# Expanding eleven pairs ahead in pass one, and making the low one-hots at mid-visit in pass three of a two-layer graph network

## The chip, the cores and the metric

The kernel runs on one core of a Trainium2 chip. The metric is the device time of one execution in microseconds; for the kernel before it is the median of three runs. One of the executions was taken with the hardware profiler; every duration below is from it. The engines are named as in the profile: PE is TensorE (PEld its weight loads), DVE is VectorE, ACT is ScalarE, POOL is GpSimd, SP is SyncE.

## The reference

A graph of 3125 nodes with 256 features and 103125 edges, which are sorted by target node, goes through two layers. The first is attention with 8 heads over the edges, a projection, and a two-layer network; the second is additive attention with a softmax over the edges of each source node. Cut to what matters:

```
def layer0(feat, src, dst, ...):
    q, k, v = projections of feat, 8 heads of 32
    score = clip(sum(q[dst] * k[src]) / sqrt(32), -10, 10)      # per edge and head
    alpha = softmax of score over the edges of each dst
    wv = segment_sum(alpha * v[src], dst)
    x = feat + wv @ Wp.T + bp
    return x + gelu(layernorm(x) @ W1.T + b1) @ W2.T + b2

def layer1(feature, src, dst, ...):
    z = leaky_relu(proj_s[src] + proj_t[dst], 0.2)
    e = z @ W_attn.T                                            # one number per edge
    alpha = exp(e - m[src]) / segment_sum(exp(e - m[src]), src)[src]
    agg = segment_sum(feature[src] * alpha, dst)
    return agg @ W_fc.T + b_fc

x = layernorm(x + layer0(x, ...)); x = layernorm(x + layer1(x, ...))
```

## The kernel before

Edges lie in tiles of 128. A visit takes 30 tiles, 15 pairs of tiles, and a window of at most 125 target nodes; 27 visits cover the graph. After a stage that makes q, k, v for all nodes come three edge passes, with the node network of layer 0 between the first and the second. Gathers of source rows are indirect DMAs that GpSimd issues, one per tile. Rows of the window's nodes are spread over edges, and edges are summed into nodes, by matmuls with one-hot matrices.

**Pass one (layer 0).** For each pair TensorE expands the window's q rows over the pair's edges (`expand`, L957) into one of five PSUM banks (`FLIGHT`), DVE multiplies them with the gathered k rows (`products`, L1566), which frees the bank, reduces, clips, and makes the messages (`messages`, L1582); TensorE sums the messages into nodes (`sum_pair`, L969). The order of TensorE is written out in `visits`: the sum of pair p, then the expansion of pair p + `AHEAD`, which is 9, with the first `AHEAD` expansions ahead of the loop. In DVE's order a step p holds the clipping of p+3, the products of p+6, the scores of p+4 and the messages of p. ScalarE makes the node one-hots that an expansion needs and the edge one-hots that a sum needs. GpSimd issues the gather of pair p when the messages of the visit before have freed its place and the expansion of p-5 is done (`expansions_seen`).

**Pass two (layer 1, scores and denominators)** is not touched.

**Pass three (layer 1, sums).** In each visit v DVE makes 30 one-hot matrices that carry the edge weights (`weighted`, L1983): those of pairs 0 to 7 (`EARLY` is 8), then adds the late sums of the visit before (`late_added`, L2003), then those of pairs 8 to 14. It then prepares the weights of the next visit. `low_onehots` (L1918) turns a row of low parts of the source numbers, spread to all partitions by a DMA, into one-hots; `high_onehots` (L1925) does it for high parts; `output` finishes the nodes of visit v-1 (L1952 to L1967); `reciprocals` (L1935, L1937) takes the denominators of the next visit's edges out of the look-up's result; the early sums are copied (L1997), and the next visit begins. TensorE sums pair after pair (`sum_rows`, L1139), with the transposed and projected output of visit v-1 after pairs 3 and 6, and the look-up of the next visit's denominators (`look`, L1147, 18 small matmuls that need the low one-hots) after pair 9. Six of the 15 pairs are gathered, nine are read back as three streams from DRAM.

SyncE issues pass three's other transfers in one order. In visit v: indices and streams of the next visit, part by part, the last stream behind the last sum of visit v (`slots_free`, L735); then, behind the low one-hots of v+1, the low rows of visit v+2 (`low_rows`, L739, 576 KB); then the store of an output and a load of node features (L755, L747). The lines that matter:

```
stream(after, c)                              # c = 2: waits for the last sum of visit v
...
sp.wait_ge(low_hot, v + 2)
low_rows(after)                               # for visit v + 2, read by DVE in visit v + 1
```

The functions that the change touches and their callers:

Of the kernel before, what the change touches and what calls it, by code (L numbers as in the profile page):

```python
# [35 lines left out]
PAIRS = G // 2  # L36
SLOTS = S // 2
FLIGHT = 5
AHEAD = 9
LEAD = 5  # L40
RING = 3
R = 2 * RING
# [27 lines left out]
def build(nc, io):  # L70

    ctx = ExitStack()
    with ctx:
# [309 lines left out]
        def visit_value(eng, field, v):  # L383

            row, top = FIELDS[field]
            return eng.value_load(vtab[0:1, bass.ds(v + row * VISITS, 1)], min_val=0, max_val=top)
# [68 lines left out]
        EARLY = (PAIRS + 1) // 2  # L455
# [453 lines left out]
        def _(pe):  # L909
# [34 lines left out]
            def expand(L, width, parity, v, p):  # L944

                if p == 0:
                    pe.wait_ge(node_in[L], v * 16 + 16)
                if p % RING == 0:
                    pe.wait_ge(hot_t[L], v * HALVES + p // RING + 2)

                if L == 0:
                    pe.wait_ge(mul1, v * PAIRS + p + 1)
                else:
                    pe.wait_ge(slots_free[1], v * PAIRS + p + 1 + PAIRS - RING)
                for i in (0, 1):
                    into = px[:, p % FLIGHT, i * C:i * C + width] if L == 0 else px[:, 2 * (p % RING) + i, 0:width]
                    mm = pe.matmul(into, hots_t[:, 2 * p + i, :], flat(visit_rows[:, bass.ds(parity, 1), 0:width]), start=True, stop=True)  # L957
                mm.then_inc(expd[L], 1)

            def sum_pair(v, p, earlier):  # L960
                pe.wait_ge(hot[0], v * PAIRS + p + 4)
                pe.wait_ge(slots_free[0], v * PAIRS + p + 1 + PAIRS)
                if p == 0:
                    pe.wait_ge(opened, v + 1)
                if p == EARLY and earlier is not None:
                    pe.wait_ge(nd, earlier * ND + NDS["acc"])
                into = pa if p < EARLY else px[:, FLIGHT]
                for i, j in enumerate(flight(p)):
                    mm = pe.matmul(into[:, 0:C + H], onehot[:, j, :], sums_in[:, 2 * (p % FLIGHT) + i, :], start=(p % EARLY == 0 and i == 0), stop=True,  # L969
                                   skip_group_check=True)  # L970
                mm.then_inc(summed, 1)
# [24 lines left out]
            def visits(v, earlier=None, last=False):  # L996

                parity, = value()
                for p in range(PAIRS):
                    if not last and p + AHEAD == PAIRS:  # L1000
                        fetch(v + 1)
                        after, = value()
                    sum_pair(v, p, earlier)
                    if p + AHEAD < PAIRS:
                        expand(0, C, parity, v, p + AHEAD)
                    elif not last:
                        expand(0, C, after, v + 1, p + AHEAD - PAIRS)
                    if earlier is not None and p == 4:
# [8 lines left out]
            parity, = value()  # L1017
            for p in range(AHEAD):
                expand(0, C, parity, 0, p)
# [111 lines left out]
            def sum_rows(v, p):  # L1131
                pe.wait_ge(hot[1], v * PAIRS + p + 1)
                if not streamed(p):
                    pe.wait_ge(gathered_x[p], v * 32 + 32)
                elif p == STREAMED[chunk(p)][0]:
                    pe.wait_ge(x_in[chunk(p)], v * 16 + 16)
                into = pa[:, 0:C] if p < EARLY else late
                for i in (0, 1):
                    mm = pe.matmul(into, weights[:, 2 * p + i, :], x_slots(p)[:, i, :], start=(i == 0 and p % EARLY == 0), stop=True,  # L1139
                                   skip_group_check=True)  # L1140
                mm.then_inc(slots_free[2], 1)

            def look(v):
                pe.wait_ge(low_hot, v + 1)
                for c in range(THIRDS):
                    for j in range(R):
                        mm = pe.matmul(px[:, c, j * 3 * W:(j + 1) * 3 * W], lo_t[:, c, j, :], recip3.rearrange("p a w -> p (a w)"), start=True, stop=True)  # L1147
                mm.then_inc(looked, 1)

            def agg_carried(v):  # L1150
                pe.wait_ge(dgs, v * len(DGS) + DGS["shift"])
                pe.matmul(pa[:, 0:C], shift_hot[:], agg[:, 0:C], start=False, stop=True, skip_group_check=True)

            def out_transposed(w):
                pe.wait_ge(gv, w * GV + GVS["agg"])
                for c in range(KC):
                    mm = pe.transpose(pn[:, c * P:(c + 1) * P], agg[:, c * P:(c + 1) * P], ident[:])
                mm.then_inc(gt, 1)

            def out_projected(w):  # L1160
                pe.wait_ge(ga, w * GA + GAS["aggT"])
                for c in range(KC):
                    mm = pe.matmul(pn[:, C:2 * C], tr[:, 0, c, :], wfc[:, c, :], start=(c == 0), stop=(c == KC - 1))
                mm.then_inc(gt, 1)

            def sums(v, earlier=None):

                for p in range(PAIRS):
                    if p == 0:
                        pe.wait_ge(early_added, v + 1)  # L1170
                    if p == EARLY and earlier is not None:
                        pe.wait_ge(gv, earlier * GV + GVS["agg"])
                    sum_rows(v, p)
                    if earlier is not None and p == 3:
                        out_transposed(earlier)
                        agg_carried(v)
                    if earlier is not None and p == 6:
                        out_projected(earlier)
                    if p == 9:
                        look(v + 1)  # L1180

            pe.wait_ge(ea, 1)
            pe.wait_ge(fv, FVS["recip2"])
            look(0)
            sums(0)
            with pe.Fori(0, total - 1) as u:
                sums(pe.snap(u + 1), u)
# [209 lines left out]
        def _(dve):  # L1397
# [517 lines left out]
            def low_onehots(v):  # L1915

                dve.wait_ge(lo_in, v * 16 + 16)
                dve.tensor_scalar(lo_t.rearrange("p c j e -> p c (j e)"), lo_row, lane, None, ALU.is_equal).then_inc(low_hot, 1)  # L1918
# [50 lines left out]
            def sums(v, earlier=None):  # L1969
                t0 = visit_value(dve, "tile", v)  # L1970
                ex = e_all[:, bass.ds(t0, LOOKED)].rearrange("p (c j) -> p c j", c=THIRDS)
                exs = ex_g[:].rearrange("p (c j) -> p c j", c=THIRDS)
                dve.tensor_scalar(shift_hot[:], iota[:], moved[:, bass.ds(v, 1)], None, ALU.is_equal).then_inc(dgs, 1)
                dve.tensor_scalar(dst_g[:], ndst_f[:, bass.ds(t0, G)], -1.0, n_tab[:, bass.ds(v, 1)], ALU.mult, ALU.subtract).then_inc(dgs, 1)
                dve.tensor_copy(exs[:, 0:2, R:SPAN], ex[:, 0:2, R:SPAN]).then_inc(dgs, 1)
                dve.wait_ge(found_set, v + 1)
                dve.tensor_tensor(exs[:, :, 0:R], ex[:, :, 0:R], found, ALU.mult).then_inc(dgs, 1)
                dve.wait_ge(dgs, v * len(DGS) + len(DGS))

                def weighted(pairs):  # L1980
                    for p in pairs:
                        for j in (2 * p, 2 * p + 1):
                            ins = dve.tensor_scalar(weights[:, j, :], iota_n[:], dst_g[:, j:j + 1], ex_g[:, j:j + 1], ALU.is_equal, ALU.mult)  # L1983
                        ins.then_inc(hot[1], 1)

                weighted(range(EARLY))
                if earlier is not None:
                    late_added(earlier)
                weighted(range(EARLY, PAIRS))
                low_onehots(v + 1)  # L1990
                high_onehots(v + 1)
                if earlier is not None:
                    output(earlier)
                reciprocals(v + 1)

                dve.wait_ge(slots_free[2], v * PAIRS + EARLY + PAIRS)
                dve.tensor_copy(agg[:, 0:C], pa[:, 0:C]).then_inc(early_added, 1)  # L1997

            def late_added(v):

                dve.wait_ge(early_added, v + 2)
                dve.wait_ge(slots_free[2], (v + 1) * PAIRS + PAIRS)
                dve.tensor_tensor(agg[:, 0:C], agg[:, 0:C], late, ALU.add).then_inc(gv, 1)  # L2003
# [10 lines left out]
            with dve.Fori(0, total - 1) as u:  # L2014
                sums(dve.snap(u + 1), u)
# [67 lines left out]
```

## Time and profile before

| | |
|---|---|
| runs, median (lowest to highest) | 3064.75 us (3057.12 to 3076.0) |
| the profiled execution | 3063.25 us |
| its span, first to last instruction | 3061.4 us |
| busy in the span: PE, DVE, ACT, POOL | 74%, 70%, 38%, 65% |
| DMA, mean over the span | 226 GB/s |

A row of a view of waits gives who waited and for whom: us in total, times, longest. A row of a timeline gives the start and the length in us, the engine, the line, the operation, the tiles, the count of like instructions in a row, and in brackets the idle time just ahead and what ended it. Starts are counted from the span's start. Lengths overlap where an engine pipelines, so the pace is read from starts. DMA-issuing instructions are shown on the queue of their engine (SPq).

### The profile page before, as it was taken

The numbers are of one execution on the slowest core, as the hardware profiler recorded it, in microseconds if no ns is written. First come the engines' busy times: TensorE is split into PE (matmuls) and PEld (weight loads), VectorE is DVE, ScalarE is ACT, GpSimd is POOL, SyncE is SP. The second block draws the span as 40 slices with busy tenths as digits, with TensorE's granted clock in tenths as the row PEclk, the third lists the DMA queues.
The fourth block names the chain that finished last, engine by engine and source line by source line (L and its number), as shares of the span: only waits on it lengthen the run. The fifth ranks groups of instructions, "written<-read, shape, count | busy, mean of one in ns | idle before, by whom it ended". The sixth has DMA issues, their size and how long they took to land.

```text
span 3061.4 us, 52711 instructions
## 1 busy us (share of the span) xinstructions
PE 2263.7 (74%) x9841; PEld 1711.4 (56%) x9842; DVE 2149.9 (70%) x6477; ACT 1176.9 (38%) x2751; POOL 1993.9 (65%) x1970
## 2 busy tenths in 40 slices
PE   6677777887777786999656666666556665889888
PEld 3455555665656564777434444444444444777776
DVE  5377777777777777222366666666766667999998
ACT  0266666666666664444322222222222210111111
POOL 0377777777777777500377777777777773666665
PEclk8799999999999998999877777777777776999999
DMA  5677777777777777112488888888888887788786
GB/s 189 207 222 231 230 225 229 229 229 232 230 230 230 231 233 214 59 41 66 137 254 258 257 257 257 257 257 257 259 258 257 258 257 235 264 268 281 263 271 222
DMA packets 358619, 691.82 MB, mean 226 GB/s; under 512 B 77381, under 2 KB 239935, under 8 KB 358570
## 3 DMA queue, kind: packets, MB, share of 16 engines
q0 software_dynamic: 134784, 425.63, 46.8%
q1 hardware_dynamic: 212122, 249.76, 26.2%
q10 hardware_dynamic: 11664, 15.87, 1.5%
q8 instruction: 20, 0.33, 0.0%
q14 instruction: 29, 0.24, 0.0%
HBM read 593.54 MB, written 97.52 MB: 226 GB/s over the span
## 4 chain that ended last, share of the span: by engine, by line
PE 32%; DMA 26%; DVE 16%; issue 14%; POOL 7%; DVEq 2%; SPq 1%; ACT 1%; POOLq 0%; ACTq 0%
PE ps_px L957 12%; DMA sb_w<-narrow_rows,sb_idx 7%; DMA sb_ring<-kv_rows,sb_idx 4%; DMA sb_ring<-proj_rows,sb_idx 4%; DVE sb_room L1983 4%; DMA sb_slots<-kv_rows,sb_idx 3%; PE ps_px L1049 3%; DMA sb_room<-kv_rows,sb_idx 3%; PE ps_pn L1098 3%; PE ps_px L1060 3%; DMA sb_xwm<-kv_rows,sb_idx 2%; POOL sb_ring L827 2%; PE ps_px L969 2%; POOL sb_w L827 2%; DVE sb_score L1572 2%
## 5 line engine op out<-in xcount | busy, mean ns | idle before, releaser
L957 PE MATMUL ps_px<-sb_room 128*128 x3240 | 984.1, 439 | 200.9 <-DVE sb_low_dots L1768 180.5
L957 PEld LDWEIGHTS ps_px<-sb_room 128*128 128x128 f32 x3240 | 675.3, 218 | 393.7 <-DVE sb_low_dots L1768 262.0
L827 POOL DMA_INDIRECT sb_ring<-proj_rows,sb_idx x324 | 312.1, 963 | 326.7 <-PE ps_px L957 238.3
L1225 ACT ACTIVATE sb_room<-sb_bits,sb_nn_tab 128x768 f32<-128x768 int16 x270 | 251.9, 933 | 632.5 <-PE ps_px L957 466.8
L827 POOL DMA_INDIRECT sb_ring<-kv_rows,sb_idx x324 | 327.4, 1010 | 195.4 <-issue 160.7
L827 POOL DMA_INDIRECT sb_w<-narrow_rows,sb_idx x324 | 318.4, 983 | 98.8 <-issue 75.9
L969 PE MATMUL ps_pa<-sb_wide,sb_onehot 128*128 128x264 f32 x864 | 254.2, 418 | 114.6 <-DVE sb_wide L1582 105.2
L969 PE MATMUL ps_px<-sb_wide,sb_onehot 128*128 128x264 f32 x756 | 213.8, 407 | 119.9 <-DVE sb_wide L1582 118.2
L1098 PE MATMUL ps_pn<-sb_room 128*128 128x75 bf16 x810 | 131.1, 311 | 225.3 <-DVE sb_room L1752 225.3
L1237 ACT ACTIVATE sb_bits<-sb_iota_w,sb_ndst_f 128x128 bf16<-128x128 f32 x810 | 276.8, 389 | 13.2 <-ACT sb_iota_w L1258 7.1
L1775 DVE SCALAR_TENSOR_TENSOR sb_prod<-sb_wide,ps_pa 128x256 f32<-128x256 f32 x750 | 280.3, 413 | 0.0
L1572 DVE TENSOR_REDUCE sb_score<-sb_prod 128x16 f32<-128x512 f32 x405 | 273.3, 675 | 0.0
L827 POOL DMA_INDIRECT sb_room<-kv_rows,sb_idx x216 | 223.3, 1034 | 65.8 <-issue 52.7
L969 PEld LDWEIGHTS ps_pa<-sb_wide,sb_onehot 128*128 128x128 f32 x864 | 152.0, 194 | 201.5 <-DVE sb_wide L1582 114.7
L1767 DVE TENSOR_TENSOR sb_wide<-ps_px,sb_w 128x512 f32<-128x512 f32 x162 | 111.3, 687 | 206.0 <-DMA sb_w<-narrow_rows,sb_idx 129.5
L1098 PEld LDWEIGHTS ps_pn<-sb_room 128*128 128x128 bf16 x810 | 107.8, 145 | 263.4 <-DVE sb_room L1752 240.8
L827 POOL DMA_INDIRECT sb_w<-feat_rows,sb_idx x162 | 158.2, 977 | 126.3 <-issue 57.2
L969 PEld LDWEIGHTS ps_px<-sb_wide,sb_onehot 128*128 128x128 f32 x756 | 135.2, 192 | 184.6 <-DVE sb_wide L1582 127.3
L1230 ACT ACTIVATE sb_room<-sb_room 128x768 f32<-128x768 f32 x270 | 220.9, 827 | 0.1
L1983 DVE TENSOR_SCALAR sb_room<-sb_iota_n,sb_dst_g,sb_ex_g 128x128 f32<-128x128 f32 x810 | 214.7, 364 | 1.0
L827 POOL DMA_INDIRECT sb_slots<-kv_rows,sb_idx x162 | 164.8, 1017 | 49.4 <-issue 39.3
L1566 DVE TENSOR_TENSOR sb_prod<-ps_px,sb_ring 128x512 f32<-128x512 f32 x162 | 111.8, 690 | 120.0 <-DMA sb_ring<-kv_rows,sb_idx 116.9
(283 smaller groups left out, 4046.7 us busy)
## 6 DMA issues: line engine op xcount, KB each, us to landing
sb_bits<-dst_short SPq DMA_DIRECT2D x280, 192.0 KB, 4.9
x_edges<-sb_ring SPq DMA_DIRECT2D x54, 768.0 KB, 4.4
sb_slots<-x_edges SPq DMA_DIRECT2D x54, 768.0 KB
x_edges<-sb_slots SPq DMA_DIRECT2D x27, 768.0 KB
sb_w<-x_edges SPq DMA_DIRECT2D x27, 768.0 KB
sb_msg<-lo_rows SPq DMA_DIRECT2D x28, 576.0 KB, 6.9
kv_rows<-sb_slots ACTq DMA_DIRECT2D x25, 256.0 KB, 2.2
sb_ring<-kv_rows,sb_idx POOLq DMA_INDIRECT x324
```

What stands on the lines that cost most here:

```text
L827: pool.indirect_dma_start(out=out[:, i, :], out_offset=None, in_=rows, in_offset=bass.IndirectOffsetOnAxis(ap=idx[:, 2 * p + i:2 * p + i + ...
L957: mm = pe.matmul(into, hots_t[:, 2 * p + i, :], flat(visit_rows[:, bass.ds(parity, 1), 0:width]), start=True, stop=True)
L969: mm = pe.matmul(into[:, 0:C + H], onehot[:, j, :], sums_in[:, 2 * (p % FLIGHT) + i, :], start=(p % EARLY == 0 and i == 0), stop=True, ski ...
L1098: mm = pe.matmul(pn[:, 0:3 * W], lo_hot[:, :, j], hi_ex[:, :, :, j].rearrange("p a n -> p (a n)"), start=False, stop=True, skip_group_chec ...
L1225: act.activation(hots_t[:, half(h), :], drow[:, h], ACT.Abs, bias=nn_tab[:, bass.ds(v, 1)]).then_inc(far[L], 1)
L1230: act.activation(hots_t[:, half(h), :], hots_t[:, half(h), :], ACT.Relu, bias=1.0, scale=-1.0).then_inc(hot_t[L], 1)
L1237: ins = act.activation(away[:, j, :], iota_w[:], ACT.Abs, bias=ndst_f[:, bass.ds(t0 + (2 * p + i), 1)])
L1566: dve.tensor_tensor(prod[:, p % 3].rearrange("p (j c) -> p j c", j=2), px[:, p % FLIGHT, :].rearrange("p (j c) -> p j c", j=2), kv_pairs[p ...
L1572: dve.tensor_reduce(score[:, p % FLIGHT], prod[:, p % 3].rearrange("p (j h d) -> p j h d", j=2, h=H), AX, ALU.add).then_inc(red1, 1)
L1767: dve.tensor_tensor(zbuf[:, pair(p), 0:C], px[:, places(p), 0:C], proj_slots(p)[:, :, 0:C], ALU.add)
L1775: ins = dve.scalar_tensor_tensor(out=prod[:, p % 3, i * C:i * C + C], in0=zbuf[:, 2 * (p % FLIGHT) + i, 0:C], scalar=0.0, in1=attn_high, o ...
L1983: ins = dve.tensor_scalar(weights[:, j, :], iota_n[:], dst_g[:, j:j + 1], ex_g[:, j:j + 1], ALU.is_equal, ALU.mult)
```

## The change

In pass one `AHEAD` is 11: eleven expansions stand ahead of the loop, and behind the sum of pair p the expansion of pair p+11. In pass three `low_onehots(v + 1)` stands between `late_added` and the weights of pairs 8 to 14, and the look-up follows pair 7. What SyncE, GpSimd and ScalarE issue, and in which order, stays.

```diff
-AHEAD = 9
+AHEAD = 11
...
                     if earlier is not None and p == 6:
                         out_projected(earlier)
-                    if p == 9:
+                    if p == EARLY - 1:
                         look(v + 1)
...
                 weighted(range(EARLY))
                 if earlier is not None:
                     late_added(earlier)
+                low_onehots(v + 1)
                 weighted(range(EARLY, PAIRS))
-                low_onehots(v + 1)
                 high_onehots(v + 1)
```

## Rows read from the trace of the kernel before

**Rows 1.** Busy time by stretch, passes one and three: us, engines (instructions), granted clock, DMA

```profile
120.00:1200.00 1080.00, 841.82 (x3416) 632.40 (x3416) 820.35 (x1790) 699.38 (x1955) 825.72 (x810) 0.98 0.78 229
...
2592.00:3054.00 462.00, 412.25 (x2239) 340.33 (x2239) 427.50 (x1244) 84.55 (x106) 304.05 (x308) 1.00 0.80 266
```

**Rows 2.** Waits of GpSimd in pass one, 121 to 1194 us: total, times, longest

```profile
POOL sb_ring L827 <- issue: 160.7, 210, 97.0
...
POOL sb_ring L827 <- PE ps_px L957: 29.3, 96, 0.3
```

**Rows 3.** Waits of DVE in pass one, 120 to 1194 us

```profile
DVE sb_prod L1566 <- DMA sb_ring<-kv_rows,sb_idx: 116.9, 104, 10.8
...
DVE sb_prod L1566 <- PE ps_px L957: 2.1, 3, 1.8
```

**Rows 4.** Timeline of TensorE, the first sum of pass one

```profile
145.61 2.10 PE L969 MATMUL ps_pa<-sb_wide,sb_onehot 128*128 128x264 f32 x4 [8.09 <-issue]
```

**Rows 5.** Timeline of DVE, one visit of pass three

```profile
2805.46 4.19 DVE L1983 TENSOR_SCALAR sb_room<-sb_iota_n,sb_dst_g,sb_ex_g 128x128 f32<-128x128 f32 x16
...
2809.90 3.67 DVE L1983 TENSOR_SCALAR sb_room<-sb_iota_n,sb_dst_g,sb_ex_g 128x128 f32<-128x128 f32 x14
2813.49 0.81 DVE L1918 TENSOR_SCALAR sb_bits<-sb_msg,sb_hn 128x2304 bf16<-128x2304 bf16 x1
...
2822.80 4.25 DVE L1983 TENSOR_SCALAR sb_room<-sb_iota_n,sb_dst_g,sb_ex_g 128x128 f32<-128x128 f32 x16
```

**Rows 6.** Timeline of TensorE, the same visit of pass three

```profile
2806.20 2.85 PE L1139 MATMUL ps_pa<-sb_slots,sb_room 128*128 128x256 f32 x12 [1.62 <-DVE sb_room L1983]
...
2815.06 1.03 PE L1139 MATMUL ps_px<-sb_slots,sb_room 128*128 128x256 f32 x4
...
2816.79 0.78 PE L1147 MATMUL ps_px<-sb_hn,sb_bits 128*128 128x75 bf16 x18
...
2819.21 2.75 PE L1139 MATMUL ps_px<-sb_w,sb_room 128*128 128x256 f32 x12
```

**Rows 7.** Timeline of SyncE's queue, the end of that visit

```profile
2822.22 0.33 SPq L735 DMA_DIRECT2D sb_w<-x_edges  x1
2823.26 0.38 SPq L739 DMA_DIRECT2D sb_msg<-lo_rows  x1
```

**Rows 8.** The line that loads the low rows, L739: its waiters, its landings

```profile
  DVE sb_bits L1918: 5.0, 6
...
DMA to landing us min/median/max: 6.0/6.9/8.3
```

**Rows 9.** The page's DMA issues: count, KB each, median us to landing

```profile
sb_msg<-lo_rows SPq DMA_DIRECT2D x28, 576.0 KB, 6.9
```

**Rows 10.** Waits of TensorE in pass three, 2592 to 3054 us (26 visits)

```profile
PE ps_pa L1139 <- DVE sb_room L1983: 38.4, 30, 2.1
PE ps_px L1139 <- DMA sb_xwm<-feat_rows,sb_idx: 3.5, 6, 0.9
PE ps_pa L1139 <- DMA sb_w<-feat_rows,sb_idx: 3.3, 5, 1.6
```

**Rows 11.** Timeline of TensorE in pass one, around a long wait

```profile
822.84 2.12 PE L969 MATMUL ps_pa<-sb_wide,sb_onehot 128*128 128x264 f32 x4 [3.21 <-DVE sb_wide L1582]
...
826.27 1.05 PE L969 MATMUL ps_pa<-sb_wide,sb_onehot 128*128 128x264 f32 x4
...
828.02 1.05 PE L969 MATMUL ps_pa<-sb_wide,sb_onehot 128*128 128x264 f32 x4
```

**Rows 12.** Busy time by stretch behind that wait (columns as in rows 1)

```profile
822.60:826.00 3.40, 3.16 (x7) 2.52 (x8) 3.40 (x11) 2.37 (x8) 2.79 (x3) 0.51 0.69 195
```

**Rows 13.** Timeline of DVE in pass three: second, third and last visit

```profile
2600.22 0.82 DVE L1918 TENSOR_SCALAR sb_bits<-sb_msg,sb_hn 128x2304 bf16<-128x2304 bf16 x1 [0.56 <-DMA sb_msg<-lo_rows]
...
2609.64 2.65 DVE L1983 TENSOR_SCALAR sb_room<-sb_iota_n,sb_dst_g,sb_ex_g 128x128 f32<-128x128 f32 x10
...
3035.45 4.19 DVE L1983 TENSOR_SCALAR sb_room<-sb_iota_n,sb_dst_g,sb_ex_g 128x128 f32<-128x128 f32 x16
```

## The prediction, made before the changed kernel was run

> **What bounds the kernel now.** I read the stretches first, then for each touched pass the waits, then one visit of pass three in order of time. One execution has three edge passes of 27 visits each. Pass one lasts from about 120 to 1200, pass two from 1495 to 2565, pass three from 2565 to the end. In pass one no compute engine is full (DVE 820 us and PE 842 us busy in 1080 us), while GpSimd issues 810 gathers in it; in pass three from its second visit on DVE is busy 427.5 us of 462 [rows 1].
>
> Pass one is paced by GpSimd. Its 810 gathers are busy for 825.72 us, 1.02 us each [rows 1], and ahead of each there is a gap of 0.30 us (29.3 us over 96 of them [rows 2]): (1.02 + 0.30) x 810 = 1069 us, which is the pass. The waits say the same. Apart from one of 97 us, ahead of the first gather, the longest gap is 0.3 us, and those ascribed to TensorE are as long as those ascribed to nothing [rows 2]. DVE waits for gathers to land (116.9 us for one of four places), for expansions of TensorE 2.1 us in the whole pass [rows 3].
>
> Pass three is paced by DVE. I take one visit in which DVE waits for no transfer: it starts at 2805.46 with the first 16 weights, makes the other 14 from 2809.90, the low one-hots at 2813.49, and the next visit starts at 2822.80 [rows 5]. The period is 17.34 us; mid-visit is 4.44 us after its start. TensorE begins at 2806.20, makes the look-up at 2816.79 and ends its last sums at 2819.21 + 2.75 = 2821.96, that is 16.50 us after DVE's start; its waits for DVE (30 in 26 visits) are almost all at the start of a visit [rows 6, 10].
>
> **Pass one, eleven in place of nine.** Per visit nothing is added: 15 expansions and 15 sums as before, each expansion two steps earlier. The expansion of pair p+11 needs the PSUM bank that the product of pair p+6 frees; DVE makes that product ahead of the messages of p, which the sum of p has waited for already. Its node one-hots stand ahead of that sum's edge one-hots in ScalarE's order. So no wait is added. What is gained is slack for two waiters, and neither is late: DVE lost 2.1 us to expansions [rows 3], GpSimd nothing that shows [rows 2]. At the start the two further expansions fall into TensorE's 8.09 us of idle time ahead of the first sum [rows 4]. I take 0; the bounds are -2 (DVE's whole wait) and +2 us (two expansions uncovered, about 0.9 us each by the step of one sum and one expansion, 1.75 us [rows 11]).
>
> **Pass three, the look-up at pair 7.** The 18 small matmuls keep their length of 0.78 us [rows 6] and change places with two pairs; TensorE's sum is unchanged, 0. They take the place of pair 8, 9.60 us after the visit's start (2815.06 [rows 6]), and need the low one-hots by then, which holds while the stall found below is under 9.6 - 4.44 - 0.8 = 4.3 us (0.8 us is the one-hots' own length [rows 5]).
>
> **Pass three, the low one-hots at mid-visit.** The instruction is as long as before, but it is wanted 3.59 us earlier (2813.49 - 2809.90 [rows 5]), and it waits for a transfer. SyncE issues that transfer (L739) behind the last stream, which waits for the last sum of the visit before: TensorE ends at 2821.96, the stream goes out at 2822.22, the rows at 2823.26 [rows 6, 7]. So it is issued 1.30 us after TensorE's end, 0.46 us after DVE has begun the next visit. From issue to landing it takes 6.0, 6.9 and 8.3 us (least, median, most of 28) [rows 8]. By the median it lands 0.46 + 6.9 = 7.36 us into the visit. Today it is wanted at 8.03 us, and DVE waits for it in 6 visits, 5.0 us together [rows 8]; after the change it is wanted at 4.44 us. DVE stands for 2.92 us. Behind it on DVE are the 14 weights of the second half, the high one-hots, the output, the reciprocals and the next visit's start; TensorE's pairs 8 to 14 wait for the weights, and the next visit for the copied sums.
>
> The stall feeds back. If DVE stands for s, its visit lasts 17.34 + s, while TensorE, which reaches pair 8 only 9.6 us into the visit, still ends 16.50 us after the start. The next transfer is then issued s earlier against the next start, and the next stall is 2.92 - s. Over two visits the stalls sum to 2.92, the mean is half of that, 1.46 us.
>
> TensorE's end is later than 16.50 in many visits. Gathers: it waits for two of them for 3.5 + 3.3 us in 26 visits [rows 10], 0.26 us a visit. Clock: ahead of each visit TensorE idles 1.62 us now [rows 6], at the granted clock 1.00 [rows 1]. With the stall this idle time becomes 1.6 + s, up to 4.5 us. In pass one an idle time of 3.21 us is followed by a stretch with a granted clock of 0.51, the lower of the two levels (1.2 of 2.4 GHz); a sum with its expansion takes 3.43 us from start to start there (822.84 to 826.27) in place of 1.75 (826.27 to 828.02) [rows 11, 12], so one fall costs 1.68 us. Nothing in pass three shows how many visits fall. Bounds are none and every visit (0 and 1.68 us); since s changes between near 0 and near 3, I take every second visit, 0.84 us. TensorE's end is then 16.50 + 0.26 + 0.84 = 17.60, the stalls of two visits sum to 2.92 + 1.10 = 4.02 and the mean stall is 2.01 us.
>
> The sum. The third visit starts at 2609.64 and the 27th at 3035.45, 24 periods [rows 13]: 17.74 us each today. With the stall each is 17.34 + 2.01 = 19.35, so 1.61 us more, for the 25 visits from the third on 40 us. The second visit: there DVE waits until 2600.22 even today [rows 13], since TensorE's end in the first hangs on first gathers; after the change the 14 weights still lie ahead of it then, +3.6 us. Together +43.9 us. The profiled execution took 3063.25 us with a span of 3061.4; the median of the runs is 3064.75, 1.5 us more. 3063.25 + 43.9 = 3107.
>
> A rule of the Trainium skill speaks against part of this: "DMA: Bandwidth & Descriptors", section "Anatomy of one DMA — SWDGE (gpsimd) path", puts a transfer on GpSimd's path at about 2.0 us and its bytes at 436 GB/s, which makes an estimate of 3.4 us for these 576 KB [rows 9]. By that rule the rows would land before mid-visit and there would be no stall; the trace does not agree, its least is 6.0 us [rows 8].
>
> **Rivals.**
> *No stall, not slower.* The transfer lands in time. It has 4.44 - 0.46 = 3.98 us. Then also today's excess of 17.74 - 17.34 = 0.40 us goes: 25 x -0.40 + 3.6 = -6, 3057 us. It decides at a landing of 4.5 us, where the mean stall makes up for what is gained. For it: DVE stalls thin out the traffic, 0.80 of the queues' time now [rows 1]. Against: none of 28 was under 6.0. The rule of the Trainium skill named above would lead here. Chance 0.06.
> *Stall, but the clock holds.* 16.76 for TensorE's end, mean stall 1.59: 25 x 1.19 + 3.6 = 33, 3097 us; without the gather waits too, which a longer visit may hide, a mean stall of 1.46 and 3093. For it: in pass three the clock is 1.00. Chance 0.20.
> *Every visit stalls in full.* If TensorE's end moved along with DVE's second half, the stall would not cancel: 25 x (17.34 + 2.92 - 17.74) + 3.6 = 67, 3130 us. Against it: TensorE goes through pairs 8 to 14 without a wait for DVE, from 2815.06 to 2821.96 [rows 6]. Chance 0.08.
> *GpSimd's gaps ascribed to TensorE are real.* Then eleven ahead gives back up to the 29.3 us of that row [rows 2], and the sum is +15, 3079 us. Against: gaps ascribed to nothing are as long. Chance 0.08.
>
> **How the numbers follow.** The forecast, stalls with some falls of the clock, has 0.58 and gives 3107; its own range is 3093 to 3125 (no fall and no gather wait, or a fall in every visit: mean stall 2.43, 25 x 2.03 + 3.6 = 54, 3117, with slower landings above that). A landing of 6.0 in place of 6.9 takes 0.45 us off each visit, 11 us: 3093 - 11 = 3082 is the lower end. Falls in every visit with landings of 7.8 us, 11 us the other way, give 3128, the upper end. Outside are the transfer in time, most of the full stall and a part of the last rival, about 0.16. One per cent, 31 us, is about what a measurement of this kernel can tell from no change. Slower by more: nearly all of 0.58, half of 0.20, and 0.08, so 0.73. Within: the other half, the in-time case and most of the last rival, 0.25. Faster: 0.02.
>
> **What would show it.** In pass three of the changed kernel the low one-hots stand behind 16 weights, with an idle time ended by the low rows in more than half of the visits, of 0 to 4.5 us, 40 to 55 us in all; periods change between about 17.4 and 21; the 14 weights, the look-up and the sums of pair 8 come after it; TensorE's wait ahead of a visit grows to 2 to 4 us and the granted clock is under 1.00 there. Pass one keeps its length within 3 us and its gaps of 0.30. I am wrong if the idle time ahead of the low one-hots is under 1 us a visit, if the transfers land in less than 4.5 us, or if GpSimd's gaps in pass one shrink.

## The result and the profile after

| | before | changed |
|---|---|---|
| median of the runs | 3064.14 us (10 runs) | 3113.64 us (10 runs) |
| lowest to highest | 3051.65 to 3076.0 | 3108.94 to 3125.66 |
| ratio, 95% interval | | 1.0168 (1.0147 to 1.019) |
| span of the profiled execution | 3061.4 us | 3119.4 us |

The change makes the kernel slower by 1.7%, 49.5 us in the medians. The profiled execution of the changed kernel took 3121.25 us; that is 7.6 us above the median and within what the runs spread.

Busy time by stretch of the changed kernel, passes one and three (columns as in [rows 1]):

```profile
120.00:1200.00 1080.00, 851.45 (x3421) 640.36 (x3421) 824.02 (x1798) 698.57 (x1958) 824.11 (x811) 0.97 0.78 229
...
2600.00:3110.00 510.00, 432.58 (x2227) 359.76 (x2226) 421.22 (x1227) 84.06 (x104) 321.01 (x306) 0.93 0.73 240
```

In pass one GpSimd's gathers are as busy as in [rows 1]. In pass three DVE does the same work in more time, the granted clock is 0.93 in place of 1.00, and DMA moves less in a microsecond.

Waits of DVE in pass three of the changed kernel, and of TensorE, 2600 to 3110 us (in total, times, longest):

```profile
DVE sb_bits L1918 <- DMA sb_msg<-lo_rows: 55.3, 16, 5.6
...
DVE sb_hn L1952 <- PE ps_pn L1163: 5.5, 7, 1.2
```
```profile
PE ps_pa L1139 <- DVE sb_room L1983: 70.1, 23, 5.9
```

DVE stands 55.3 us for the low rows, where it was 5.0 us [rows 8]. A second wait is new: DVE's output (L1952) waits for TensorE's projection (L1163). TensorE's wait ahead of a visit has grown from 38.4 to 70.1 us [rows 10].

Two visits in a row, timeline of DVE:

```profile
2794.85 4.23 DVE L1983 TENSOR_SCALAR sb_room<-sb_iota_n,sb_dst_g,sb_ex_g 128x128 f32<-128x128 f32 x16
2799.01 0.41 DVE L2003 TENSOR_TENSOR sb_agg<-sb_agg,ps_px 128x256 f32<-128x256 f32 x1
2804.09 0.82 DVE L1918 TENSOR_SCALAR sb_bits<-sb_msg,sb_hn 128x2304 bf16<-128x2304 bf16 x1 [4.67 <-DMA sb_msg<-lo_rows]
2804.82 3.67 DVE L1983 TENSOR_SCALAR sb_room<-sb_iota_n,sb_dst_g,sb_ex_g 128x128 f32<-128x128 f32 x14
...
2816.99 4.18 DVE L1983 TENSOR_SCALAR sb_room<-sb_iota_n,sb_dst_g,sb_ex_g 128x128 f32<-128x128 f32 x16
2821.10 0.41 DVE L2003 TENSOR_TENSOR sb_agg<-sb_agg,ps_px 128x256 f32<-128x256 f32 x1
2821.43 0.81 DVE L1918 TENSOR_SCALAR sb_bits<-sb_msg,sb_hn 128x2304 bf16<-128x2304 bf16 x1
...
2828.65 0.42 DVE L1952 TENSOR_TENSOR sb_hn<-ps_pn,sb_bfc 128x256 f32<-128x256 f32 x1 [1.20 <-PE ps_pn L1163]
...
2835.63 1.11 DVE L1983 TENSOR_SCALAR sb_room<-sb_iota_n,sb_dst_g,sb_ex_g 128x128 f32<-128x128 f32 x4
```

The first visit stands 4.67 us at mid-visit and lasts 22.14 us; the second does not stand there and lasts 18.64. The 14 weights come after the low one-hots in both.

TensorE and SyncE's queue in the same two visits, timelines:

```profile
2795.59 2.85 PE L1139 MATMUL ps_pa<-sb_slots,sb_room 128*128 128x256 f32 x12 [0.15 <-DVE sb_room L1983]
2798.28 1.03 PE L1139 MATMUL ps_pa<-sb_w,sb_room 128*128 128x256 f32 x4
...
2809.23 2.75 PE L1139 MATMUL ps_px<-sb_w,sb_room 128*128 128x256 f32 x12
2817.73 5.48 PE L1139 MATMUL ps_pa<-sb_slots,sb_room 128*128 128x256 f32 x12 [5.74 <-DVE sb_room L1983]
2823.00 1.50 PE L1139 MATMUL ps_pa<-sb_w,sb_room 128*128 128x256 f32 x4
...
2833.46 2.75 PE L1139 MATMUL ps_px<-sb_w,sb_room 128*128 128x256 f32 x12
```
```profile
2795.68 0.33 SPq L735 DMA_DIRECT2D sb_w<-x_edges  x1
2796.73 0.38 SPq L739 DMA_DIRECT2D sb_msg<-lo_rows  x1
...
2812.24 0.33 SPq L735 DMA_DIRECT2D sb_w<-x_edges  x1
2813.29 0.38 SPq L739 DMA_DIRECT2D sb_msg<-lo_rows  x1
...
2836.47 0.33 SPq L735 DMA_DIRECT2D sb_w<-x_edges  x1
```

Busy time by stretch around those first matmuls (columns as in [rows 1]):

```profile
2817.10:2823.90 6.80, 6.17 (x15) 4.92 (x16) 6.80 (x25) 0.00 (x0) 4.04 (x5) 0.50 0.70 227
```

In the first visit the rows go out at 2796.73, 1.88 us after its start, and DVE has them at 2804.09. TensorE ends at 2811.98, so the next rows go out at 2813.29, before the next visit has begun: no wait there. But TensorE has then idled for 5.74 us and starts the second visit at a granted clock of 0.50, the lower level: its first 12 matmuls take 5.27 us from start to start (2817.73 to 2823.00) in place of 2.69 (2795.59 to 2798.28). It ends 19.22 us after DVE's start in place of 16.50 [rows 6]. The next visit has begun by then (2835.63), the last stream goes out at 2836.47, and the rows behind it are late again.

The changed kernel by visit, five visits (columns as in [rows 1]):

```profile
2776.39:2794.85 18.46, 17.73 (x85) 15.11 (x86) 16.41 (x48) 3.23 (x4) 10.82 (x11) 0.82 0.68 221
2794.85:2816.99 22.14, 16.51 (x89) 13.17 (x87) 16.40 (x48) 3.23 (x4) 13.76 (x14) 1.00 0.78 255
2816.99:2835.63 18.64, 17.90 (x85) 15.22 (x86) 16.36 (x49) 3.23 (x4) 10.61 (x11) 0.82 0.65 211
2835.63:2857.54 21.91, 16.62 (x89) 13.17 (x87) 16.49 (x49) 3.23 (x4) 13.71 (x13) 0.93 0.75 248
2857.54:2874.90 17.36, 16.63 (x86) 14.36 (x86) 16.29 (x49) 3.23 (x4) 12.32 (x12) 0.89 0.71 235
```

Long and short visits take turns. The granted clock is lower in the short ones; the fourth line, 0.93, shows that it can fall before the long visit has ended.

### The profile page after: what moved, and what is told of

It is laid out like the page before. It is cut to its first block, busy times and chain, and to the rows that moved or that the text cites. A ratio compares the mean times of both kernels' runs of the same rounds, so it can differ in the third digit from the quotient of the medians.

```text
span 3119.4 us, 52736 instructions
## 1 busy us (share of the span) xinstructions
PE 2295.3 (74%) x9841; PEld 1739.4 (56%) x9842; DVE 2154.1 (69%) x6477; ACT 1176.1 (38%) x2751; POOL 2012.2 (65%) x1970
## 4 chain that ended last, share of the span: by engine, by line
PE 32%; DMA 25%; issue 14%; POOL 13%; DVE 13%; DVEq 2%; SPq 1%; POOLq 1%; ACT 1%; ACTq 0%
PE ps_px L957 10%; DMA sb_w<-narrow_rows,sb_idx 7%; POOL sb_ring L827 5%; PE ps_pa L1139 4%; DMA sb_ring<-proj_rows,sb_idx 4%; POOL sb_room L827 4%; DMA sb_slots<-kv_rows,sb_idx 4%; DMA sb_ring<-kv_rows,sb_idx 3%; PE ps_pn L1098 3%; PE ps_px L1049 3%; DMA sb_msg<-lo_rows 3%; PE ps_px L1060 3%; PE ps_px L1139 3%; DMA sb_xwm<-kv_rows,sb_idx 2%; POOL sb_xwm L827 2%
## 5 line engine op out<-in xcount | busy, mean ns | idle before, releaser
L827 POOL DMA_INDIRECT sb_w<-feat_rows,sb_idx x162 | 183.4, 1132 | 127.6 <-issue 62.3
L1139 PE MATMUL ps_pa<-sb_slots,sb_room 128*128 128x256 f32 x540 | 162.2, 450 | 81.9 <-DVE sb_room L1983 70.1
L827 POOL DMA_INDIRECT sb_xwm<-feat_rows,sb_idx x162 | 156.8, 968 | 79.6 <-issue 43.9
```

The lines of the kernel that those rows point to most:

```text
L827: pool.indirect_dma_start(out=out[:, i, :], out_offset=None, in_=rows, in_offset=bass.IndirectOffsetOnAxis(ap=idx[:, 2 * p + i:2 * p + i + ...
```

## The experiments

Theory: the loss is the late transfer of the low rows, wanted at mid-visit and issued only behind TensorE's last sum and the last stream, with the clock's falls on top. Rivals: the loss is in pass one; it is in the place of the look-up; the place of the one-hots costs by itself; the falls of the clock cost nothing.

Each ratio is taken against runs of the kernel before from the same round, and is not the quotient of the medians shown.

| run | median us | ratio to before (95%) |
|---|---|---|
| e1, low one-hots at mid-visit alone | 3114.53 | 1.0156 (1.0139 to 1.0173) |
| e2, eleven ahead alone | 3067.56 | 1.0001 (0.9988 to 1.0015) |
| e3, look-up after pair 7 alone | 3063.05 | 0.9991 (0.9974 to 1.0009) |
| e4, full change, low rows ahead of the last stream | 3077.61 | 1.0044 (1.0023 to 1.0066) |
| e5, full change, low rows as soon as their place is free | 3057.94 | 0.9984 (0.9967 to 1.0001) |
| e6, before, low rows as soon as their place is free | 3056.35 | 0.9987 (0.9973 to 1.0002) |
| e7, full change, low one-hots behind pair 11 | 3083.37 | 1.0065 (1.0039 to 1.0091) |
| e8, full change, six further matmuls a visit | 3100.39 | 1.0128 (1.01 to 1.0157) |
| e9, e6 with the look-up after pair 7 | 3052.96 | 0.9972 (0.9958 to 0.9986) |

**e1, e2, e3: the three edits one by one.** Each is one hunk of the change on the kernel before.

> The low one-hots at mid-visit alone; nine ahead and the look-up after pair 9 as before. If the late low rows are the whole cause, this kernel costs what the full change costs: 3105 to 3120 us against 3064, with 45 to 60 us of DVE's idle time ahead of the low one-hots, large in every second visit. If eleven ahead or the look-up at pair 7 carried the loss, it stays within 10 us of 3064.

> Eleven ahead alone. If pass one is paced by GpSimd, 3064 within 6 us, the gathers still about 1.32 us from start to start and no gap over 0.3 us. If part of the loss of the changed kernel is in pass one, over 3074; if the gaps of GpSimd ascribed to TensorE are real waits, under 3045.

> The look-up after pair 7 alone, low one-hots behind all weights as before. They are done 8.9 us into the visit, the look-up is reached at 9.6, so nothing waits: 3064 within 6 us; the first visit may lose 2 to 3 us of its wait for the look-up. If the look-up's place carries the loss (it then waits for the low one-hots in most visits), over 3074.

The mid-visit place alone gives the whole loss, with 47.8 us of idle time ahead of the low one-hots from 2600 us on; the other two give none. That settles where it is. In e2 GpSimd is busy for 823.56 us between 120 and 1200 us, as before. In e3 the wait that changes most is that of the first visit of pass three, for the look-up, 12.0 us before; waits of DVE in e3, 2550 to 3050 us:

```profile
DVE ps_px L1935 <- PE ps_px L1147: 9.5, 1, 9.5
```

**e4: the low rows ahead of the last stream.** In SyncE's visit, on top of the full change:

```diff
+                    if c == THIRDS - 1:
+                        fetch(v + 2)
+                        later_tile, = value()
+                        sp.wait_ge(low_hot, v + 2)
+                        sp.sem_inc(sp_seen, 1)
+                        low_rows(later_tile)
+                        fetch(v + 1)
+                        after, = value()
                     stream(after, c)
-                fetch(v + 2)
-                after, = value()
-                sp.wait_ge(low_hot, v + 2)
-                sp.sem_inc(sp_seen, 1)
-                low_rows(after)
```

> The full change, and SyncE issues the low rows ahead of the last stream in place of behind it; both still wait for the last sum. If the 6.9 us are mostly the time behind the stream's 768 KB, the rows land 3 to 5 us after issue, in time or up to 1 us late: 3050 to 3075 us. If the 6.9 us belong to the transfer itself, only the 1.04 us of the earlier issue are gained, half of it in each visit: 3098 to 3110 us, with still 40 us of idle time ahead of the low one-hots. If the mid-visit place costs by itself, whatever the rows do, as the full change: 3105 to 3120.

Measured 3077.61 us (runs from 3060.73 to 3086.8), 2.6 us above the first range and far below the other two. Timelines of SyncE's queue and of DVE, one visit of e4 (three lines were added, so L1918 is L1921 here):

```profile
2818.50 0.38 SPq L739 DMA_DIRECT2D sb_msg<-lo_rows  x1
2819.38 0.34 SPq L735 DMA_DIRECT2D sb_w<-x_edges  x1
```
```profile
2817.37 4.25 DVE L1986 TENSOR_SCALAR sb_room<-sb_iota_n,sb_dst_g,sb_ex_g 128x128 f32<-128x128 f32 x16
2821.54 0.41 DVE L2006 TENSOR_TENSOR sb_agg<-sb_agg,ps_px 128x256 f32<-128x256 f32 x1
2823.12 0.82 DVE L1921 TENSOR_SCALAR sb_bits<-sb_msg,sb_hn 128x2304 bf16<-128x2304 bf16 x1 [1.17 <-DMA sb_msg<-lo_rows]
```

The rows land 4.6 us after issue here, and DVE stands 1.17 us. In the 17 visits of e4 in which DVE waits for them they land after 4.2 to 6.9 us, 5.0 in the median. So some 2 of the 6.9 us were the place behind the stream; the other 5 stay, and no run takes them apart. The Trainium skill, "DMA: Bandwidth & Descriptors", section "Queues, rings and completion order", has descriptors of one ring consumed in ring order by each engine; that the same transfer lands sooner when it is issued ahead of the stream agrees with it.

**e5 and e6: the low rows as soon as their place is free.** The same lines, but ahead of the wait for the last sum, once on the full change (e5) and once on the kernel before (e6):

```diff
+                    if c == THIRDS - 1:
+                        ...
+                        sp.wait_ge(low_hot, v + 2)
+                        low_rows(later_tile)
+                        ...
                     sp.wait_ge(slots_free[2], v * PAIRS + PAIRS + STREAMED[c][-1] + 1)
...
                     stream(after, c)
...
-                low_rows(after)
```

> The full change, and SyncE issues the low rows of the visit after next as soon as the low one-hots at mid-visit have freed their place, ahead of the wait for the last sum. If the loss is the late transfer and nothing else, DVE does not wait for it any more, the visits last 17.4 to 17.7 us, the granted clock stays at 1.00, and the time is 3050 to 3066 us. If the place of the one-hots itself costs, over 3085.

> The kernel before with the same earlier issue of the low rows, the one-hots behind all weights as before. Only the 5.0 us that DVE waited for them there can go: 3055 to 3064 us by every theory. It tells whether the mid-visit place brings anything once its rows are in time: e5_rows_early and this within 5 us of each other if it brings nothing.

e5 has the one-hots at mid-visit and none of the loss. Busy time of its pass three, and DVE's wait for the rows from 2600 to 3050 us:

```profile
2600.00:3050.00 450.00, 404.67 (x2218) 337.95 (x2218) 418.33 (x1227) 84.08 (x104) 308.60 (x303) 1.00 0.79 268
```
```profile
DVE sb_bits L1921 <- DMA sb_msg<-lo_rows: 0.9, 2, 0.5
```

The wait is gone and the clock is at 1.00 again. The place of the one-hots costs nothing by itself that the runs can tell (the interval ends at 1.0001). e6, without any of the three edits, is 1.6 us faster, which the runs do not tell apart: with the rows in time the edits bring nothing that shows either.

**e7: the low one-hots four pairs later.**

```diff
+                weighted(range(EARLY, 12))
                 low_onehots(v + 1)
-                weighted(range(EARLY, PAIRS))
+                weighted(range(12, PAIRS))
```

> The full change with the low one-hots behind the weights of pair 11, about 2.1 us later than at mid-visit. If what counts is when the rows are wanted against when they land, the stalls of two visits sum to about 1.1 to 1.4 us in place of over 4, TensorE's idle time stays near 2 us and the clock does not fall: 3066 to 3080 us. If any place ahead of the last weights costs the same, 3105 to 3120.

Measured 3083.37 us, 3 us above the range. Wanting the rows later takes away 30 of the 49.5 us, so it is the deadline that counts; but the clock did not hold as expected. Busy time of pass three in e7, and DVE's wait in it:

```profile
2600.00:3076.00 476.00, 421.47 (x2220) 351.74 (x2218) 419.89 (x1225) 84.05 (x104) 313.40 (x305) 0.96 0.76 256
```
```profile
DVE sb_bits L1918 <- DMA sb_msg<-lo_rows: 27.3, 15, 4.5
```

The idle time is 27.3 / 26 = 1.05 us a visit, where 0.55 to 0.7 were expected; 4.5 us of it are the second visit's.

**e8: TensorE kept at work in the stall.** Behind the last sum of each visit of the full change:

```diff
+            def kept_busy(v):
+                for event, n in ((None, 2), (picked, 2), (found_set, 2)):
+                    if event is not None:
+                        pe.wait_ge(event, v + 2)
+                    for i in range(n):
+                        pe.matmul(px[:, 3, 0:C], ident[:], wfc[:, 0, :], start=True, stop=True, skip_group_check=True)
...
+                kept_busy(v)
```

> The full change with six further matmuls of TensorE a visit into an unused bank, two behind the last sum, two behind each step of the reciprocals; their result is read by nothing. They fill part of the idle time that the stall leaves. If the falls of the clock are part of the loss, the granted clock in pass three goes from 0.93 to over 0.97, the visits behind a stall end near 16.5 to 17.5 us in place of 18.7, and the time falls to 3085 to 3105 us although TensorE has 2.6 us more to do in each visit. If the stall alone is the loss, 3113 to 3130.

Busy time of pass three in e8, and DVE's wait in it:

```profile
2600.00:3090.00 490.00, 475.02 (x2543) 399.62 (x2542) 421.75 (x1229) 85.70 (x106) 317.47 (x304) 1.00 0.73 247
```
```profile
DVE sb_bits L1926 <- DMA sb_msg<-lo_rows: 40.9, 23, 5.4
```

With more work on TensorE the kernel is 13 us faster than the full change. The clock stays at 1.00, and the idle time at mid-visit falls from 55.3 to 40.9 us, 1.57 us a visit. By the medians the falls of the clock are about a quarter of the loss. By the profiled executions it is more: from the third visit to the last the period is 18.84 us here and 19.77 in the changed kernel (17.74 before), so 0.93 of 2.03 us. The rest is the stall without them.

**e9: what the runs point to.** e6 and the look-up after pair 7.

> The kernel before with two edits: SyncE issues the low rows as soon as their place is free, ahead of the last stream, and the look-up follows pair 7. The first takes the waits of 5.0 us for the low rows and some shortening of visits with it, the second 1.7 to 2.5 us of the first visit's wait for the look-up: 3052 to 3060 us, 5 to 10 us under the kernel before. If e5_rows_early and e6_before_early were under the kernel before by chance alone, 3064 within 4 us.

3052.96 us, 0.28% under the kernel before, with an interval that leaves out 1. It beats both kernels, the one before by little.

## Why the prediction was right, and where it missed

The time, 3113.64 us, lies 6.6 us above the forecast of 3107 and inside its range; the profiled execution, 3121.25, does too. The mechanism held; the term that missed is the period without the stall, 17.7 us in place of 17.34. By its steps:

- *Pass one, 0.* Held: e2 is 1.0001 of before. The rival that GpSimd's gaps ascribed to TensorE are real has fallen: with eleven ahead the gaps are still 0.3 us, more of them are now ascribed to nothing, and the gathers take the same time. One reading missed without a cost: DVE's waits for expansions did not shrink but grew, from 2.1 us [rows 3] to 6.7 us. Waits of GpSimd in pass one of the changed kernel:

```profile
POOL sb_ring L827 <- issue: 83.2, 273, 0.3
...
POOL sb_ring L827 <- PE ps_px L957: 11.3, 37, 0.3
```

- *The look-up at pair 7, 0.* Held for the steady visits. Left out was the first visit, where it takes 2.5 us off a wait (e3). The second visit stands 5.6 us for its rows; the first two together cost 2.5 us more than before, where the sum had 3.6 for the second alone.
- *The stall at mid-visit that halves itself.* Held, and it is the cause: e1 has it alone, e5 takes it away alone. The forecast was 2.01 us a visit. The wait below, from the third visit's start on, falls in the 24 visits ahead of the last: 49.7 / 24 = 2.07.

```profile
DVE sb_bits L1918 <- DMA sb_msg<-lo_rows: 49.7, 15, 4.7
```

- *No fall of the clock, 1.46 to 1.59 us a visit.* As its own rival this was not what happened. In e8, where the clock holds, the stall from the third to the 26th visit is 1.38 us in the mean, and the period of 18.84 is near this rival's 17.34 + 1.59 = 18.93.
- *One fall costs 1.68 us, in every second visit.* The frequency held: from the third visit on the granted clock is 0.82 to 0.91 in each short visit and 0.93 to 1.00 in each long one. The size held in the mean: by the timelines TensorE ends 1.1 to 2.7 us later than 16.50 in the short visits, 1.9 in the mean, gathers included; the visit shown above is the latest. Over all 24 its end is 17.71, where 17.60 was forecast.
- *The term that missed: 17.34 us for a visit without its stall.* From the third visit (2618.22) to the 27th (3092.65) the period is 474.43 / 24 = 19.77 us in place of 19.35. Less the stall of 2.07 that leaves 17.70, so 0.36 us more than the sum had. Of these, 0.23 are DVE's wait for the projection (5.5 us in 24 visits): a late TensorE was priced only through the next transfer. The other 0.13 are visits without either wait that last a little longer: the one of [rows 5] is the shortest of the kernel before. The sum let today's whole excess of 0.40 us over it go, though DVE's waits for the rows make up only 0.18 of it (4.4 us from the third to the 26th visit).
- *What came of the sum.* In the profiled executions the 24 periods cost 10.0 us more than forecast, the first two visits 1.1 less and the last 0.8 less, so pass three as a whole takes 52.0 us longer in place of 43.9. The spans differ by 6.1 us more, since pass three begins at 2571.36 in place of 2565.30. That is not pass one, whose last gather ends 3.8 us earlier; in the profiles of all eleven kernels here that start lies between 2559.6 and 2573.4, and the medians differ by 49.5 us only.
- *The swing.* It was forecast smaller: periods of 17.4 to 21 us and 2 to 4 us of TensorE's idle time ahead of a visit. From the third visit on they are 17.3 to 22.2 us and 0.15 to 5.9 us.
- *No stall.* Fell: the transfers take 7.0 us in the median, 5.6 at least. The rule of base and bytes of the Trainium skill ("DMA: Bandwidth & Descriptors", "Anatomy of one DMA — SWDGE (gpsimd) path", an estimate of 3.4 us for this size) is stated for transfers that GpSimd issues, and this one is SyncE's; so the trace does not contradict it. The 3.4 us are not reached here even ahead of the stream, where the least that was seen is 4.2 us (e4). Transfers of the line L739 in the changed kernel:

```profile
DMA to landing us min/median/max: 5.6/7.0/8.2
```

- *Every visit stalls in full.* Fell: long and short visits take turns.

## What to carry to other kernels

Before an instruction is moved ahead, ask what it waits for and when that is issued, not only when it lands today: by its median a transfer had 0.7 us of slack at the old place and was 2.9 us late at the new one, and its issue hung on the end of the visit before. Moving the issue as well took the loss away (e5). It did not make the move of the one-hots pay (e6): the small gain of e9 comes with the earlier issue and the earlier look-up, and with the one-hots at their old place. A stall that is fed back by one engine's end halves itself, but the idle time that it leaves on TensorE can lower the clock and give part of that back.

## What the runs showed that was not expected

The stall and the clock together made a swing over two visits, of about 22 and 18 us: a stall of 4.7 us leaves TensorE idle for 5.7, the next visit runs its first matmuls at the lower clock, ends 1.1 to 2.7 us late, and so makes the rows late for the visit behind it. In e8, at the full clock, the swing is smaller: the wait for the rows is spread over 23 visits in place of 16. One thing bounds it: when TensorE is late, DVE's output waits for the projection, which holds the next visit back too. So in the seven visits with that wait the next rows still go out 1.7 to 1.9 us after the next visit's start, and a larger fall shows as that wait (0.33 us where TensorE ends 18.3 us after the visit's start, 1.20 where it ends at 19.2) and not as a longer stall.

With six further matmuls a visit in TensorE's idle time, whose result nothing reads, the changed kernel got 13 us faster (e8). And of the 6.9 us that the transfer of 576 KB takes, only about 2 were due to the stream ahead of it (e4); what makes up the other 5 was not measured apart.
